# Expert tiles begun in filling order, with a shorter routing end, in a fused graph-attention and mixture-of-experts kernel

### What is the reference?

```python
x = x + gnn(layernorm(x), src, dst, edge_attr_3, ...)            # 8 heads of 32
f = layernorm(x)
logits = softmax(relu(f @ router_w1 + router_b1) @ router_w2 + router_b2)
top_w, top_i = top_k(logits, 2)
routing_weights = softmax(top_w)
h1 = relu(einsum("bsd,edh->bseh", f, expert_w1) + expert_b1)      # D = H = 256, 6 experts
h2 = relu(einsum("bseh,ehf->bsef", h1, expert_w2) + expert_b2)
expert_out = einsum("bsef,efo->bseo", h2, expert_w3) + expert_b3
x = x + sum(take(expert_out, top_i) * routing_weights)
```

### What does the change do?

The tiles are numbered in the order in which they fill. After part 0, at least 3 full tiles exist, and after part 1 at least 11, so a first table lists tiles 0 to 10 from the counts of parts 0 and 1, and a second one the rest from the final counts; VectorE makes the first ahead of `choose(2)` and the second behind it. Tiles 0 to 2 are loaded once part 0 has landed, tiles 3 to 10 once part 1 has, and the others once all has. In part 2 only three windows are scattered before the adds begin; the other six are scattered two DMAs at a time behind the adds of tiles 0 to 5. Neighbouring tiles among the first eleven may hold the same node under different experts, so each of their adds waits for the landing of those of the tile before. The first 12 tiles are written out, and the loop runs from tile 12. `choose` has fewer and wider instructions and takes its running sums along the windows ahead of the `rank` products; constants are made by GpSimd behind the gathers, where VectorE made them within the pass. ScalarE takes the first exponential of parts 0 and 1 ahead of a normalisation, and a square root ahead of the first deviation. The reciprocal of the divisors is taken for each group of windows, and the output's first copy is stored in pieces.

```diff
+ENTRIES = NE * len(PARTS)
+READY = [-(-(TOPK * P * n - NE * (TW - 1)) // TW) for n in (8, 16)]
+AHEAD = READY[-1] // UT + 1
+EARLY = 3
+assert READY == [3, 11] and AHEAD * UT == READY[-1] + 1
...
@@ -480,24 +496,36 @@
                 for n, w in enumerate((expert_w1, expert_w2, expert_w3)):
                     sp.dma_start(w_res[:, e * 3 + n, :, :], w[e, :, :].rearrange("(a p) f -> p a f", p=P)).then_inc(s_wres, 16)
-            sp.dma_start(out[0:(NW - 1) * P, :].rearrange("(w p) c -> p w c", p=P), xs[:, 0:NW - 1, :]).then_inc(s_pads, 16)
+            for f, (w0, n) in enumerate(NORMS):
+                sp.wait_ge(s_scale, f + 1)
+                whole_n = min(w0 + n, NW - 1) - w0
+                sp.dma_start(out[w0 * P:(w0 + whole_n) * P, :].rearrange("(w p) c -> p w c", p=P), xs[:, w0:w0 + whole_n, :]).then_inc(s_pads, 16)
             sp.dma_start(out[(NW - 1) * P:NODES, :], xs[0:TAIL, NW - 1, :]).then_inc(s_pads, 16)
+            sp.wait_ge(s_masks, 18 + TB)
             sp.dma_start(expert_rows[SPARE:SPARE + TW, :].rearrange("(j p) c -> p j c", p=P), pad_rows).then_inc(s_pads, 16)
-            sp.wait_ge(s_table, 1)
-            for e in range(NE):
-                at_row = sp.value_load(pad_at[0:1, e:e + 1], min_val=0, max_val=SPARE - TW)
-                sp.dma_start(expert_rows[ds(at_row, TW), :].rearrange("(j p) c -> p j c", p=P), pad_rows).then_inc(s_pads, 16)
             def load_rows_of(t, u):
                 sp.wait_ge(s_y, t + 1)
                 row = sp.value_load(tile_row[0:1, ds(t, 1)], min_val=0, max_val=SPARE)
                 sp.dma_start(rows_in[:, u * TB:(u + 1) * TB, :], expert_rows[ds(row, TW), :].rearrange("(j p) c -> p j c", p=P)).then_inc(s_tile[u], 16)
-            sp.wait_ge(s_pads, 16 * (3 + NE))
-            sp.wait_ge(s_scattered, 1)
-            for u in range(UT):
-                load_rows_of(u, u)
-            with sp.Fori(1, NTP // UT) as i:
+            whole = len(NORMS) + 2
+            sp.wait_ge(s_pads, 16 * whole)
+            sp.wait_ge(s_table, 1)
+            sp.wait_ge(s_scat[0], 16 * TOPK * windows_of(0)[1])
+            for t in range(READY[0]):
+                load_rows_of(t, t % UT)
+            sp.wait_ge(s_scat[1], 16 * TOPK * windows_of(1)[1])
+            load_rows_of(READY[0], READY[0] % UT)
+            sp.wait_ge(s_table, 2)
+            for e in range(NE):
+                at_row = sp.value_load(pad_at[0:1, e:e + 1], min_val=0, max_val=SPARE - TW)
+                sp.dma_start(expert_rows[ds(at_row, TW), :].rearrange("(j p) c -> p j c", p=P), pad_rows).then_inc(s_pads, 16)
+            for t in range(READY[0] + 1, READY[1]):
+                load_rows_of(t, t % UT)
+            sp.wait_ge(s_pads, 16 * (whole + NE))
+            sp.wait_ge(s_scat[2], 16 * TOPK * windows_of(2)[1])
+            load_rows_of(READY[1], READY[1] % UT)
+            with sp.Fori(AHEAD, NTP // UT) as i:
                 for u in range(UT):
                     load_rows_of(UT * i + u, u)
             for u in range(UT):
...
@@ -545,23 +573,50 @@
                 pool.dma_start(xs[:, w0:w0 + n, :], bias_b[:, :].unsqueeze(1).broadcast_to([P, n, C]), accum_op=ALU.add).then_inc(s_xb[i], 16)
 
+            pool.wait_ge(s_hd, NK)
+            pool.wait_ge(s_red, NQ)
+            pool.wait_ge(s_prod, NK)
+            pool.iota(node_no[:, :], [[P, NW]], 0, 1, allow_small_or_imprecise_dtypes=True).then_inc(s_masks, 1)
+            pool.iota(count_e[:, :], [[RX, H]], 0, 0, allow_small_or_imprecise_dtypes=True).then_inc(s_masks, 1)
+            pool.iota(dump_row[:, :], [[P, TOPK]], DUMP, 1, allow_small_or_imprecise_dtypes=True).then_inc(s_masks, 1)
+            pool.iota(dump_all[:, :], [[P, TOPK]], DUMP, 1, allow_small_or_imprecise_dtypes=True).then_inc(s_masks, 1)
+            pool.memset(pad_rows, 0.0).then_inc(s_masks, 1)
+            pool.memset(keep_8, 1.0).then_inc(s_masks, 1)
...
+            pool.iota(halves[:, :].rearrange("p (a b) -> p a b", b=2), [[1, halves.shape[1] // 2], [0, 2]], (READY[-1] + 1) // 2, 0, allow_small_or_imprecise_dtypes=True).then_inc(s_masks, 1)
+            pool.memset(one_of, 1.0).then_inc(s_masks, 1)
...
+            pool.tensor_scalar(is_node[:, :], node_no[:, NW - 1:NW], float(NODES), None, ALU.is_lt).then_inc(s_masks, 1)
+            pool.memset(keep_8[:, 0:8 * H:8], 0.0).then_inc(s_masks, 1)
+            pool.memset(keep_9[:, 0:9 * H:9], 0.0).then_inc(s_masks, 1)
+            for j in range(TB):
+                pool.tensor_scalar(pad_rows[:, j, NODE_COL:H], iota_part[:, 0:1], float(NODES + j * P), None, ALU.add).then_inc(s_masks, 1)
+
+            def scatter(part, w):
+                for c in range(TOPK):
+                    pool.indirect_dma_start(
+                        out=expert_rows[:, :], out_offset=bass.IndirectOffsetOnAxis(ap=place[:, w, c:c + 1], axis=0),
+                        in_=acc[:, w, :], in_offset=None).then_inc(s_scat[part], 16)
+
             for part in range(len(PARTS)):
                 w0, n = windows_of(part)
                 pool.wait_ge(s_place, part + 1)
-                for w in range(w0, w0 + n):
-                    for c in range(TOPK):
-                        pool.indirect_dma_start(
-                            out=expert_rows[:, :], out_offset=bass.IndirectOffsetOnAxis(ap=place[:, w, c:c + 1], axis=0),
-                            in_=acc[:, w, :], in_offset=None).then_inc(s_scat, 16)
-            pool.wait_ge(s_scat, 16 * TOPK * NW)
-            pool.sem_inc(s_scattered, 1)
-
+                for w in range(w0, w0 + (n if part + 1 < len(PARTS) else EARLY)):
+                    scatter(part, w)
 
             pool.sem_inc(s_added, 2)
 
             def add_tile(t, v):
                 pool.wait_ge(s_y, t + UT + 1)
-                if not first(t):
+                if isinstance(t, int) and 0 < t < READY[-1]:
+                    pool.wait_ge(s_add[1 - v], 16 * TB * ((t + 1) // 2))
+                if not isinstance(t, int) or t >= READY[-1]:
                     others = pool.value_load(tile_wait[0:1, ds(t, 1)], min_val=16 * TB, max_val=16 * TB * (NT // 2))
                     pool.wait_ge(s_add[1 - v], others)
                 pool.sem_inc(s_gate_pool, 1)
@@ -575,10 +630,14 @@
                 pool.wait_ge(s_add[v], landed)
                 pool.sem_inc(s_added, 1)
 
-            add_tile(0, 0)
-            add_tile(1, 1)
-            added(0, 16 * TB)
-            with pool.Fori(1, NT // 2) as i:
+            w_late = windows_of(len(PARTS) - 1)[0] + EARLY
+            for t in range(AHEAD * UT):
+                add_tile(t, t % 2)
+                if t:
+                    added(1 - t % 2, 16 * TB * ((t + 1) // 2))
+                if w_late + t < NW:
+                    scatter(len(PARTS) - 1, w_late + t)
+            with pool.Fori(AHEAD * UT // 2, NT // 2) as i:
                 add_tile(2 * i, 0)
                 added(1, 16 * TB * i)
                 add_tile(2 * i + 1, 1)
...
+            act.wait_ge(s_hd, NK)
+            act.activation(rsm[:, 5, 0:1], iota_part[:, 0:1], ACT.Sqrt)
...
             keep_turned(2)
             deviation(3)
+            soft(0)
             normalise(3)
-            soft(0)
...
             normalise(5)
+            gap(1)
             hidden(4)
             keep_turned(5)
-            soft(1)
-            gap(1)
             hidden(5)
             keep_turned(6)
...
@@ -865,11 +923,17 @@
                     layer2(t, u, u % 2)
                     turned(t + 2, (u + 2) % UT, u % 2)
                     layer1(t + 1, (u + 1) % UT, (u + 1) % 2)
-            act.wait_ge(s_table, 1)
+            soft(2)
             turned(0, 0, 0)
             turned(1, 1, 1)
+            gap(2)
+            act.wait_ge(s_table, 1)
             layer1(0, 0, 0)
-            with act.Fori(0, NT // UT) as i:
+            for i in range(AHEAD):
+                if i == AHEAD - 1:
+                    act.wait_ge(s_table, 2)
+                tiles(i, UT)
+            with act.Fori(AHEAD, NT // UT) as i:
                 tiles(i, UT)
             tiles(NT // UT, NT % UT)
 
...
@@ -1112,12 +1176,11 @@
                 t.then_inc(s_lps, 1)
 
             def rank(part):
-                m = windows_of(part)[1] * H
+                n = windows_of(part)[1]
                 pe.wait_ge(s_pick, part + 1)
-                mm(bank[6 + part % 2][:, 2 * P:2 * P + m], before[:, :], picks[:, 0:m], start=True, stop=True)
-                mm(bank[6 + part % 2][:, 3 * P:3 * P + m], ones[:, :], picks[:, 0:m], start=True, stop=True).then_inc(s_rank, 1)
-
-            picks = places[:, :, :].rearrange("p w h -> p (w h)")
+                mm(bank[6 + part % 2][:, 2 * P:2 * P + H], before[:, :], sums_p[:, n - 1:n * H:n], start=True, stop=True)
...
@@ -1151,7 +1211,7 @@
                 pe.sem_inc(s_gate_pe, 1)
                 for kb in range(2):
                     for j in range(TB):
-                        o = pe.transpose(bank[6 + v][:, kb * TW + j * P:kb * TW + (j + 1) * P],
```

(192 more changed lines are left out.)

75 lines of the change are left out of this document (17 added, 58 removed).

### What does the profiler show before the change?

How to read it: one execution, slowest core, us unless ns; L and a number is a source line. 1 busy time by engine, 2 the same in 40 slices (tenths; PEclk the granted TensorE clock), 3 DMA queues, 4 the chain that set the end, 5 groups by cost and what they waited for, 6 DMA issues and landing times.

```text
span 997.4 us, 21244 instructions
## 1 busy us (share of the span) xinstructions
PE 821.6 (82%) x4984; PEld 591.4 (59%) x4985; DVE 710.4 (71%) x2019; ACT 539.9 (54%) x1599; POOL 606.8 (61%) x579
## 2 busy tenths in 40 slices
PE   4977699999999999899999999964663069999993
PEld 3844366666766657666676656643442058888882
DVE  6669888898989889888898888877767113334341
ACT  2546576776766657666676766653640023433331
POOL 2067777777777777777777777510065715555553
PEclk9988999999999899999999999987765579999997
DMA  7365444544545445454454454593234424555451
GB/s 185 119 180 168 125 143 133 145 129 132 141 134 142 132 132 141 130 137 133 133 139 137 132 135 141 167 173 123 99 134 153 174 70 84 91 93 92 90 86 18
DMA packets 84241, 128.22 MB, mean 129 GB/s; under 512 B 18208, under 2 KB 60112, under 8 KB 84145
## 3 DMA queue, kind: packets, MB, share of 16 engines
q0 software_dynamic: 35408, 77.76, 32.4%
q1 hardware_dynamic: 46691, 48.65, 16.1%
q10 hardware_dynamic: 2046, 0.67, 0.3%
HBM read 99.83 MB, written 25.38 MB: 126 GB/s over the span
## 4 chain that ended last, share of the span: by engine, by line
PE 48%; DVE 13%; DMA 8%; issue 8%; POOL 6%; ACT 2%; DVEq 1%; POOLq 0%; SPq 0%; ACTq 0%
PE banks L1053 16%; PE banks L998 11%; DMA out_dram<-msg,work 6%; PE banks L1011 5%; PE banks L1161 4%; PE banks L986 4%; POOL expert_rows L553 3%; POOL ring L538 2%; PE banks L1186 2%; DVE msg L1440 2%; DVE work L1430 2%; DVE fwd L1460 1%; POOL out_dram L569 1%; DVE acc_mem L1505 1%; PE banks L1018 1%
## 5 line engine op out<-in xcount | busy, mean ns | idle before, releaser
L538 POOL DMA_INDIRECT ring<-node_tab,src_col x440 | 450.5, 1024 | 182.2 <-issue 128.9
L1053 PE MATMUL banks<-msg,hot 128*128 128x264 f32 x880 | 258.2, 420 | 12.3 <-DVE msg L1440 10.5
L1430 DVE SCALAR_TENSOR_TENSOR work<-work,a_col,banks 128x256 f32<-128x256 f32 x440 | 191.1, 476 | 51.6 <-ACT work L672 32.2
L998 PE MATMUL banks<-hotT,big 128*128 128x256 bf16 x1320 | 192.6, 282 | 8.3 <-DVE work L1430 2.9
L1053 PEld LDWEIGHTS banks<-msg,hot 128*128 128x128 f32 x880 | 156.9, 198 | 56.0 <-DVE msg L1440 35.6
L998 PEld LDWEIGHTS banks<-hotT,big 128*128 x1320 | 131.0, 99 | 43.5 <-issue 19.6
L1440 DVE TENSOR_TENSOR msg<-ring,ex 128x528 f32<-128x528 f32 x220 | 153.6, 698 | 0.0
L569 POOL DMA_INDIRECT out_dram<-msg,work x60 | 93.9, 1565 | 94.3 <-DMA out_dram<-msg,work 62.8
L685 ACT ACTIVATE xn<-iota_free,drel_col 128x128 f32<-128x128 f32 x440 | 149.9, 390 | 0.0
L672 ACT ACTIVATE work<-banks 128x512 f32<-128x512 f32 x220 | 128.8, 586 | 20.7 <-PE banks L986 11.3
L1161 PE MATMUL banks<-big,ring 128*128 128x256 f32 x488 | 116.3, 381 | 1.3 <-ACT big L850 1.3
(11 more groups left out here) (284 smaller groups left out, 912.1 us busy)
## 6 DMA issues: line engine op xcount, KB each, us to landing
drel_b<-drel_log SPq DMA_DIRECT2D x55, 256.0 KB, 3.5
ring<-expert_rows SPq DMA_DIRECT2D x32, 264.0 KB, 2.7
ring<-node_tab,src_col POOLq DMA_INDIRECT x440, 3.4
ring<-in_L_ffn_expert_w_dram SPq DMA_DIRECT2D x18, 256.0 KB, 6.2
big<-in_x_dram SPq DMA_DIRECT2D x3, 1024.0 KB, 6.7
out_dram<-big SPq DMA_DIRECT2D x1, 3072.0 KB
node_tab<-ring SPq DMA_DIRECT2D x4, 680.0 KB, 3.4
acc_mem<-in_x_dram SPq DMA_DIRECT2D x4, 640.0 KB, 7.3
```

Source lines behind the costliest of these rows:

```text
L538: pool.indirect_dma_start(out=gath[:, k % RING, j, :], out_offset=None, in_=node_tab[:, :], in_offset=bass.IndirectOffsetOnAxis(ap=src_col ...
L998: t = mm(bank[2 + k % 2][:, half * EB:(half + 1) * EB], flat(h_parts[:, ds(w, 1), s, half * P:(half + 1) * P]), hotT[:, k % 4, :], start=s ...
L1053: t = mm(bank[4 + m % 2][:, 0:CA], hot[:, m % 3, j, :], msg[:, m % 3, j, :], start=j == 0, stop=j == 1)
L1430: t = dve.scalar_tensor_tensor(prod[:, k % NPR, half, :], renc[:, k % 2, half, :], a_col[:, half, 1:2], bank[2 + k % 2][:, half * EB:(half ...
```

### How long did it take before?

| what | value |
|---|---|
| median of 3 runs | 1002.46 us (998.41 to 1005.09) |
| the profiled execution's own time | 999.32 us |
| its span | 997.4 us |
| PE / DVE / ACT / POOL busy | 82% / 71% / 54% / 61% |
| scatters, L553 | 50, 51.3 us busy |
| adds, L569 | 60, 93.9 us busy |

### What was predicted before the run?

GpSimd's scatters were taken to bound the end of routing. A first add 44 us earlier, less about 5 us given back in the tiles, made 39 to 40 us off: 962 us, range 948 to 978 (8 in 10).

### What happened to the run time?

Change in run time: -3.3%.

The changed kernel took 968.96 us (median of 4, 967.01 to 972.42) against 1003.63 us (median of 4) for the kernel before. The ratio is 0.9667 with a 95% interval of 0.9622 to 0.9713. The prediction was 962 us, with a range of 948 to 978.

What follows compares the result with a forecast made beforehand.

Steps and rivals of the forecast that it cites:

- The bound: End of routing: GpSimd bounds it, each scatter taking 0.97 us and 0.30 us of issue, about 43.4 us for 34.
- The first add: After routing: 22 scatters of 1.27 us end near 775, so the first add comes near 777, 44 us earlier.
- Part 1's places: Routing, part 1's choice: places ready near 746, where they were ready at 757.
- The wait of 7.07 us: Part 1's choice: the early exponential takes most of this wait out.
- The twelve scatters among the adds: Behind adds of tiles 0 to 5: 15 us of scatters, 13 hidden by 2.20 us landing waits, 2 to 5 left.
- the tile step: Tiles from the first add: 5.6 us each, TensorE without gaps and GpSimd with a landing in each step.
- The late rows of tile 4: Early tiles: late loads of tile 4 give back 1 or 2 us.
- The strongest way to the other side: First 12 tiles: landing adds queue behind scatters and loads, 9.4 us a tile for 5.6; 46 us back, time 1008 us.
- The sum: Whole kernel: 44 us earlier first add less 5 given back, about 39 to 40 us off.
- forecast 4 us: Pass and first routing steps: masks, reciprocal and square root moved away take some 4 us more off.

### Why was the prediction right, and where it missed?

The kernel went from 1003.63 to 968.96 us. The main cause of the gain is the early start of the adds: tiles begin while part 2 is still chosen and scattered, and the shorter routing end brings everything ahead of that forward. In the traces the stretch from the end of the pass over the edges to the first add went from 132.6 to 85.7 us, 46.9 us. The shorter routing end alone, with the filling order undone, brings 12.6 of these and about 16 us of the time; the filling order brings 34.3 of them and gives 19.2 back in the tiles, about 15 to 18 us net. The main cause of the give-back, 17.9 us over the 30 tiles (164.4 to 182.4 us from the first tile's add to the last one's), is that the adds of tiles 1 to 10 wait for those of the tile before to land: with that wait taken out, 11.5 us came back.

**The bound was read rightly.** The forecast was that GpSimd's scatters, 0.97 us and 0.30 us of issue each, hold back the first tile. With the filling order undone and the shorter routing end kept, the kernel took 988.65 us, ratio 0.9844; its 50 scatters ran without a gap, the last at 787.86 against 799.78 before, and its first add came at 810.07 against 821.07. With all of part 2's scatters put ahead of the first add, 12 more, the stretch to that add grew by 14.0 us.

**The first add was sized rightly.** It was forecast near 777 us, from 22 scatters behind part 1's places; the trace has it at 776.88. Part 1's places were forecast near 746; they were written at 744.81. The wait of 7.07 us for ScalarE's exponential in part 1 fell to 0.57 us. VectorE's rows in the changed kernel, behind that wait and at the places:

```profile
737.73 0.20 DVE L1687 TENSOR_REDUCE big<-big 128x8 f32<-128x48 f32 x1 [0.57 <-ACT big L856]
...
744.81 0.25 DVE L1732 CAST work<-big 128x16 int32<-128x16 f32 x1
```

One link was another than forecast: part 1's scatters did not wait for its places. GpSimd was still at part 0's and came to them at 747.39, some 2.3 us after the places were written, so its 38 scatters ran without a gap from 725.05, where before GpSimd stood idle for 6.17 us between the two parts.

**The twelve scatters among the adds cost less than forecast, and for a reason that was half wrong.** The forecast was that 2.20 us of waiting in each step hide most of them, and that 2 to 5 us are left. The waits that hide them are longer and were made by the change itself: the first six steps took 44.5 us with two scatters in each, and 45.7 us with all scatters put ahead of the adds. That kernel took 986.51 us against 968.96, so the scatters cost nothing that can be seen where they stand.

**The step that missed is the tile step.** The prediction took the 2.20 us of idle time between the tiles of the kernel before, which the profile puts down to the adds' DMA, as the whole landing wait, and so let the first eleven tiles cost 5.6 us each and 2 to 5 us beside that. A true landing wait makes the step 7.7 us in the changed kernel, and the ten steps to tile 10 take 75.4 us where they took 56.9. Three more runs show it. With no scatter among the adds nine of these ten steps are 7.6 to 8.1 us. With this wait in every tile of the kernel before, and nothing else changed, the time went from about 1004 to 1048.32 us (one execution), 7.11 us a step. With the wait gone from the first eleven tiles of the changed kernel (the odd tiles' adds went to a second table), the time fell to 957.18 us, ratio 0.9532 against 0.9667, and the tile stretch from 182.4 to 170.9 us.

What the 2.20 us really were can be seen in two tiles of the kernel before, in its timeline of all engines (L1773 is the weighting of a tile, L569 its adds):

```profile
898.05 0.62 DVE L1773 TENSOR_SCALAR msg<-msg,ring 128x256 f32<-128x256 f32 x2
...
900.30 1.55 POOL L569 DMA_INDIRECT out_dram<-msg,work  x1 [2.20 <-DMA out_dram<-msg,work]
...
903.67 0.62 DVE L1773 TENSOR_SCALAR msg<-msg,ring 128x256 f32<-128x256 f32 x2
...
905.90 1.70 POOL L569 DMA_INDIRECT out_dram<-msg,work  x1 [2.19 <-DMA out_dram<-msg,work]
```

VectorE's work ends at 898.67 and 904.29, and the adds start 1.63 and 1.61 us behind it. The adds follow VectorE, which follows TensorE, busy for 160.27 of the 164.42 us; the idle time was slack, whatever releaser the row names. The second add of the tile before the first of these started at 896.54; with the 4.97 us of a landing and the 0.85 us up to the next add, as the run with the wait in every tile has them, a wait for it would have held this add until about 902.4 (an estimate), and it started at 900.30. In the changed kernel the chain of waits runs through the landings instead:

```profile
829.13 0.41 POOL out_dram L624
829.53 1.47 issue
831.00 5.01 DMA out_dram<-msg,work
...
836.13 0.49 issue
...
836.85 0.47 POOL out_dram L624
837.32 1.40 issue
838.72 5.03 DMA out_dram<-msg,work
```

One tile is 0.41 + 1.47 us to the second add, 5.01 us to its landing, and 0.84 us of GpSimd's waits and issue: 7.7 us. The Trainium skill, in "DMA: Bandwidth & Descriptors", section "Anatomy of one DMA — SWDGE (gpsimd) path", puts the fixed cost of a DMA near 2.0 us, most of it the receipt of the last write. These rows agree that landing is dear next to issue, but of their 5.0 us the 1.8 us of GpSimd's instruction leave 3.2 us for an indirect add, more than that, and the measurement decides.

**The late rows of tile 4 were seen and sized too small.** The forecast gave 1 or 2 us. TensorE idled 3.57 us for them in the changed kernel and then ran at a granted clock of 0.57 from 784 to 788 us. While the landing waits last they hide most of it: with the rows of tiles 4 to 6 loaded ahead of the padding the tile stretch went from 182.4 to 181.2 us. Without those waits this brought 3 us (170.9 to 167.95 us). Neither is the whole price, since TensorE then waited for the rows of tile 7, 2.85 and 2.17 us.

**The strongest way to the other side** was a step of 9.4 us for the first 12 tiles, from adds that land in turn and queue behind scatters and loads. Its first half came, as the landing waits of 7.7 us; the queueing did not. With the waits gone, a tile with two scatters took 6.38 us, which is GpSimd's issue alone.

**The sum.** The forecast was 44 us less 5; the traces give 44.2 us at the first add less 17.9, 26.2 at the last tile's. So the give-back was 13 us larger than forecast. The median of 968.96 us lies nearer to the forecast of 962, since the medians differ by 34.7 us where the two traces' spans differ by 26.7. The traced execution of before lies under its kernel's median (999.32 us against 1003.63), and that of the changed kernel above its own (972.42 against 968.96). The pass ends at 683 to 691 us in six traces with the new routing end and at 688 and 695 us in two with the old. Some of the forecast 4 us from moving the constants out of the pass may be there, but this spread doesn't show it. That the time lies 7 us from the forecast is in part luck: the 8 us by which the medians lie further apart than the traces have no cause that a run shows, and they make up for over half of the mis-sized term.

### What carries over to other kernels?

When work is begun early in another order, look at which waits the old order made rare. Here the order by expert needed a landing wait only where the expert changed, and the filling order needs one in each early tile, with a step of 7.7 us for one of 5.6. It has more of them behind the early tiles too: the steps from tile 11 to tile 14 were 6.6, 7.2 and 7.6 us, each ended by an add's landing. Idle time on an engine that another engine paces is no measure of the wait that ends it: to price a true wait, add up issue, landing and restart, or find a place where nothing else is slow. Work moved out of one tile's way can land in another's: the padding, put behind the loads of tiles 4 to 6, held up tile 7. Short independent work, like the scatters here, is best put into waits that must be there anyway.

### What did the runs show of the hardware?

An indirect add of 128 rows of 1 KB to DRAM is issued in 1.6 to 1.8 us and lands 5.0 us after its start in a chain in which the next one waits for it. The same chain in the kernel before, with no other work in GpSimd's queue, had landings mostly of 3.9 to 5.3 us. Back to back on GpSimd, a scatter takes 0.96 us and an add 1.56 us, each with 0.30 us between, and twelve scatters sent among the adds did not slow the tiles beyond that issue time. A gap on TensorE in the tiles cost more than its length: around the end of one of 4.07 us, from 780 to 784 us, the granted clock was 0.50, and two products took 3.62 and 2.56 us that take 1.89 at 1.00.
